# Routed expert rows scaled at eviction and added in memory, with the early down-weight halves placed anew

### Which function is being tuned?

```python
hid = hidden_states + attn_out
x2 = rmsnorm(hid, ln2_w).reshape(-1, h)
probs = jax.nn.softmax(x2 @ gate_w.T, axis=-1)
top_w, top_i = jax.lax.top_k(probs, TOPK)
top_w = top_w / jnp.sum(top_w, axis=-1, keepdims=True)
wfull = jnp.sum(jax.nn.one_hot(top_i, E) * top_w[..., None], axis=1)
gu = jnp.einsum('th,eih->tei', x2, w1)
act = silu(gu[..., :I]) * gu[..., I:]
down = jnp.einsum('tei,ehi->teh', act, w2)
routed = jnp.einsum('te,teh->th', wfull, down)
shared = (silu(sg) * su) @ sh_down_w.T
return hid + (routed + shared).reshape(b, s, h)
...
x = x + jnp.tanh(g_ffn[1]) * ffn(layernorm(x))
```

### Which lines change?

Routed rows are now multiplied by their token's weight when ScalarE copies them out of PSUM. For that a scattered row carries the 16 weights of its token and its token number (288 columns in place of 272), and the routing no longer works out which choice an expert is. `ytab` becomes three tables of one row for each token, set to zero beforehand; block r is added into table r mod 3 by an adding scatter, which waits until the scatter of block r - 3 has landed. The end loads three tables and adds them to `xs` on VectorE alone. Of the seven early down-weight low halves, GpSimd makes five, all ahead of its scatters of batch 2, and VectorE the other two. One of the three fills of `xtab` and the zeroing of `ytab` are issued two masks later in the cross attention.

```diff
-XROW = D + E1
-YROWS = B * S * TOPK
+XROW = D + 2 * E1
+CHAINS = 3
+YROWS = B * S + P
...
-        DN_EARLY, DN_IN_D, DN_FIRST = 7, 7, 7
+        DN_EARLY, DN_IN_D, DN_FIRST = 7, 7, 5
...
+        def added(r):
+            return A_ROWS[r % CHAINS] + 16 * (r // CHAINS + 1)
...
+        YIN_AT = (3840, 8352, 39936)
+        YORDER = [r % CHAINS for r in range(BLOCKS - CHAINS, BLOCKS)]
+        YPARTS = [(c, 0, T) for c in YORDER[:-1]] + [(YORDER[-1], 0, T // 2), (YORDER[-1], T // 2, T)]
...
@@ SP, in the loop over masks @@
+                if t == 3:
+                    n = PADS - 1
+                    sp.dma_start(xtab[P * PAD * n:P * PAD * n + P * PAD, :].rearrange("(a p) n -> p a n", p=P),
+                                 padrow[:, None, :].broadcast_to([P, PAD, XROW])).then_inc(ld["pad"], 16)
+                    for n in range(CHAINS):
+                        sp.dma_start(ytab[YROWS * n:YROWS * n + YROWS, :].rearrange("(a p) n -> p a n", p=P),
+                                     padrow[:, None, 0:D].broadcast_to([P, YROWS // P, D])).then_inc(ld["pad"], 16)
...
@@ SP, at the end @@
+            for part, (c, lo, hi) in enumerate(YPARTS):
+                sp.wait_ge(y_rows[c], added(BLOCKS - CHAINS + YORDER.index(c)))
+                rows = ytab[YROWS * c + P * lo:YROWS * c + P * hi, :].rearrange("(t p) n -> p t n", p=P)
+                sp.dma_start(yin(c, lo, hi), rows).then_inc(ld_y[part], 16)
+            for n in range(T // 2):
                 sp.wait_ge(e_out, n + 1)
-                sp.dma_start(out[:, t, :], xs[:, t, :]).then_inc(st_out, 16)
+                sp.dma_start(out[:, 2 * n:2 * n + 2, :], xs[:, 2 * n:2 * n + 2, :]).then_inc(st_out, 16)
...
@@ GpSimd @@
                         if b == B - 2:
-                            for s in range(4):
+                            for s in range(DN_FIRST):
                                 dn_lo(s)
                         scatter_rows(b)
-                if k == JOB["E", TB * (B - 2) + TB - 1]:
-                    for s in range(4, DN_IN_D):
-                        dn_lo(s)
...
                 pool.wait_ge(e_yr, r + 1)
+                if r >= CHAINS:
+                    pool.wait_ge(y_rows[r % CHAINS], added(r - CHAINS))
                 nc.gpsimd.indirect_dma_start(
                     ytab, bass.IndirectOffsetOnAxis(ap=dstI[:, r:r + 1], axis=0), yb[:, r % XB, :],
-                    None).then_inc(y_rows[r % XB], 16)
-            for t in PSUM:
-                pool.wait_ge(e_ys, S_ORDER["S", t] + 1)
-            for n, (part, t) in enumerate(POOL_SUMS):
-                ...
-                nc.gpsimd.tensor_tensor(xs[:, t, :], xs[:, t, :], yin(part, t), ALU.add).then_inc(e_pool_side, 1)
+                    None, compute_op=ALU.add).then_inc(y_rows[r % CHAINS], 16)
...
@@ VectorE: e_rank (four operations go), e_weights, e_chosen (goes) @@
-                step(V.tensor_tensor(eq[:, :, :, :], vv[:, :, None, :].broadcast_to([P, TB, TOPK, E1]),
-                                     m8[:, :, 0:TOPK, None].broadcast_to([P, TB, TOPK, E1]), ALU.is_equal))
-                step(V.tensor_tensor(eqk ...))
-                step(V.tensor_reduce(krow ...))
-                V.tensor_tensor(xrow[:, :, D:XROW], krow[:, :, :], ...)
...
-                run(V.tensor_tensor(wts[:, :, :], w, mx8[:, :, 10:11].broadcast_to([P, TB, E1]), ALU.mult))
+                run(V.tensor_tensor(xrow[:, :, D:D + E1], w, mx8[:, :, 10:11].broadcast_to([P, TB, E1]), ALU.mult))
+                run(V.tensor_copy(xrow[:, :, D + E1:XROW],
+                                  tokn[:, TB * b:TB * b + TB, None].broadcast_to([P, TB, E1])))
...
+                if i - 1 in SPLIT_AT and SPLIT_AT[i - 1][0] == "dn" and SPLIT_AT[i - 1][1] >= DN_FIRST:
+                    dn_lo(SPLIT_AT[i - 1][1])
...
+            def combine(part, lo, hi):
+                dve.wait_ge(ld_y[part], 16)
+                settle()
+                dve.wait_ge(e_ys, S_ORDER["S", hi - 1] + 1)
+                ins = V.tensor_tensor(xs[:, lo:hi, :], xs[:, lo:hi, :], yin(YPARTS[part][0], lo, hi), ALU.add)
+                run(ins) if part < CHAINS - 1 else ins.then_inc(e_out, 1)
...
                 if n == 4:
                     e_route(B - 1)
-                if n == UNITS_N - 3:
                     e_weights(B - 1)
-                    e_chosen(B - 1)
...
+                if n == UNITS_N:
+                    combine(0, 0, HEAD)
+                if n == UNITS_N + 1:
+                    combine(1, 0, HEAD)
+            for part in range(CHAINS - 1):
+                combine(part, HEAD, T)
+            for t in range(0, T, 2):
+                combine(CHAINS - 1 + 2 * t // T, t, t + 2)
...
@@ ScalarE, expert_out @@
                 if r >= XB:
-                    act.wait_ge(y_rows[r % XB], A_ROWS[r % XB] + 16 * (r // XB))
+                    act.wait_ge(y_rows[(r - XB) % CHAINS], added(r - XB))
                 A.activation(yb[:, r % XB, :], bank[6 + SUM["R", r] % 2][:, 0:D], ACT.Copy,
-                             scale=YSCALE).then_inc(e_yr, 1)
+                             scale=wrow[:, r:r + 1]).then_inc(e_yr, 1)
...
-            for part, t in POOL_SUMS:
-                act.wait_ge(ld_y[part], 16)
-                A.activation(yin(part, t), yin(part, t), ACT.Copy, scale=ws[:, t, k:k + 1]).then_inc(e_act_side, 1)
```

More of the change, by code:

```diff
@@ L137, in flamingo @@
         xg = arm[:, 0:XB * XROW].rearrange("p (r n) -> p r n", r=XB)
-        yb = arm[:, 1088:1088 + XB * D].rearrange("p (r n) -> p r n", r=XB)
+        yb = arm[:, XB * XROW:XB * XROW + XB * D].rearrange("p (r n) -> p r n", r=XB)
         xgT = arm[:, 41984:43008].bitcast(fp16).rearrange("p (r l n) -> p r l n", r=XB, l=2)
@@ L274, in flamingo @@
         kb, kbs = sb("kb", [P, T, E1], bf16), sb("kbs", [P, B, E1], bf16)
-        wts, m8 = sb("wts", [P, 2, E1]), sb("m8", [P, 2, 8])
+        m8 = sb("m8", [P, 2, 8])
         vv = sb("vv", [P, 2, E1])
-        eq = front[:, 2304:2432].rearrange("p (u k e) -> p u k e", u=2, k=TOPK)
         rowsI = sb("rowsI", [P, T, TOPK], i32)
-        ws = sb("ws", [P, T, TOPK])
-        iota16, eob, tok4, jcol = sb("iota16", [P, E1]), sb("eob", [P, E1], bf16), sb("tok4", [P, T]), sb("jcol", [P, 1])
-        eqk, krow = front[:, 2432:2560].rearrange("p (u k e) -> p u k e", u=2, k=TOPK), sb("krow", [P, 2, E1])
+        iota16, eob, tokn, jcol = sb("iota16", [P, E1]), sb("eob", [P, E1], bf16), sb("tokn", [P, T]), sb("jcol", [P, 1])
         tables = [arm[:, 11776 + 48 * k:11776 + 48 * k + 48] for k in range(5)]
-        ejf, dstf, ejI, rbI, dstI = tables[0], tables[1], *(w.bitcast(i32) for w in tables[2:])
-        pcol, spare, tgy = sb("pcol", [P, 8]), sb("spare", [P, XB]), sb("tgy", [P, 1])
+        ejf, wrow, ejI, rbI, dstI = tables[0], tables[1], *(w.bitcast(i32) for w in tables[2:])
+        pcol, spare, tgy = sb("pcol", [P, 8]), sb("spare", [P, 1]), sb("tgy", [P, 1])
         junk = sb("junk", [P, E1])
@@ L287, in flamingo @@
         xtab = nc.dram_tensor("xtab", (E1 * RANKS + P, XROW), f32, kind="Internal").ap()
-        ytab = nc.dram_tensor("ytab", (YROWS + XB * P, D), f32, kind="Internal").ap()
+        ytab = nc.dram_tensor("ytab", (CHAINS * YROWS, D), f32, kind="Internal").ap()
         wqo = hid[:, 0:4, :].rearrange("p (k c) n -> p k c n", k=2)
@@ L395, in flamingo @@
         SUM = {key: n for n, key in enumerate(SUMS)}
-        PSUM, VSUM = (0, 1, 2), range(3, T)
-        POOL_SUMS = [(part, t) for part in range(TOPK) for t in PSUM]
+        def added(r):
+            return A_ROWS[r % CHAINS] + 16 * (r // CHAINS + 1)
         ACT_SIDE = {key: 1 + n for n, key in enumerate(
             [key for b in range(B - 1) for key in [(kind, TB * b + u) for kind in ("hi", "hs") for u in range(TB)]
-             + [("exp", b)]] + [("exp", B - 1)] + [(kind, T - TB + u) for kind in ("hi", "hs") for u in range(TB)]
-            + [("ys", *key) for key in POOL_SUMS])}
+             + [("exp", b)]] + [("exp", B - 1)] + [(kind, T - TB + u) for kind in ("hi", "hs") for u in range(TB)])}
         POOL_SIDE = {key: 1 + n for n, key in enumerate(
-            [(kind, TB * b + u) for b in range(B) for kind in ("lo", "xs") for u in range(TB)]
-            + [("sum", *key) for key in POOL_SUMS])}
+            [(kind, TB * b + u) for b in range(B) for kind in ("lo", "xs") for u in range(TB)])}
         XT2 = {key[:2]: 1 + n for n, key in enumerate([key for key in VO_ORDER if key[0] == "T"])}
@@ L417, in flamingo, with yin @@
         S_ORDER = {key: n for n, key in enumerate(key for key in SUMS if key[0] == "S")}
[L419 to L424, removed]
+        YIN_AT = (3840, 8352, 39936)
+        YORDER = [r % CHAINS for r in range(BLOCKS - CHAINS, BLOCKS)]
+        YPARTS = [(c, 0, T) for c in YORDER[:-1]] + [(YORDER[-1], 0, T // 2), (YORDER[-1], T // 2, T)]
+        def yin(c, lo, hi):
+            return arm[:, YIN_AT[c] + D * lo:YIN_AT[c] + D * hi].rearrange("p (t n) -> p t n", n=D)
         MISC = {}
@@ L500, in _ @@
```

(75 more changed lines are left out.)

### What does the profiler show before the change?

How to read it: one execution, slowest core, us unless ns; L and a number is a source line. 1 busy time by engine, 2 the same in 40 slices (tenths; PEclk the granted TensorE clock), 3 DMA queues, 4 the chain that set the end, 5 groups by cost and what they waited for, 6 DMA issues and landing times. The chain is left out here.

```text
span 775.2 us, 15801 instructions
## 1 busy us (share of the span) xinstructions
PE 633.3 (82%) x4745; PEld 489.6 (63%) x4745; DVE 623.9 (80%) x2267; ACT 449.1 (58%) x1107; POOL 174.8 (23%) x216
## 2 busy tenths in 40 slices
PE   3778356898788793779999999999998689999990
PEld 2555223676667681557878778877896467577760
DVE  6769569999997886867888889888878378988877
ACT  1842124887778772546666565665577227765642
POOL 4423311111000010100011041104024431544435
PEclk9979756999999995989999999999999889999995
DMA  9601289900200025000011121112110223344455
GB/s 325 237 29 35 67 265 350 334 9 9 109 15 8 2 109 216 28 1 2 15 28 43 41 86 42 43 28 85 54 42 30 92 88 105 114 128 129 133 171 170
DMA packets 50157, 74.02 MB, mean 95 GB/s; under 512 B 5212, under 2 KB 42044, under 8 KB 48924
## 3 DMA queue, kind: packets, MB, share of 16 engines
q1 hardware_dynamic: 43644, 59.09, 24.0%
q0 software_dynamic: 4560, 12.72, 4.6%
q10 hardware_dynamic: 1872, 1.21, 0.5%
HBM read 39.44 MB, written 33.56 MB: 94 GB/s over the span
## 5 line engine op out<-in xcount | busy, mean ns | idle before, releaser
L657 POOL TENSOR_TENSOR rstd<-powin,nhalf 128x1 f32<-128x1 f32 x51 | 38.1, 751 | 338.3 <-DVE powin L724 270.9
L2091 PE MATMUL bank<-arm 128*128 128x256 f16 x768 | 95.5, 275 | 2.3 <-DVE arm L1142 2.3
L1473 ACT COPY arm<-bank 128x512 f32<-128x512 f32 (+5 forms) x135 | 70.8, 565 | 44.2 <-PE bank L1855 31.1
L2091 PEld LDWEIGHTS bank<-arm 128*128 128x128 f16 x768 | 75.6, 99 | 18.8 <-issue 3.3
L1723 ACT ACTIVATE armW<-bank 128x512 f16<-128x512 f32 x64 | 38.0, 594 | 67.3 <-PE bank L2091 67.2
L2315 PE MATMUL bank<-arm 128*128 (+1 forms) x378 | 68.1, 317 | 0.8
L1549 ACT ACTIVATE arm<-arm,nmC 128x256 f32<-128x256 f32 x128 | 57.2, 505 | 10.9 <-DVE nmC L989 10.1
L1995 PE MATMUL bank<-arm 128*68 128x128 f32 x512 | 61.8, 275 | 0.6 <-ACT arm L1473 0.6
L1995 PEld LDWEIGHTS bank<-arm 128*68 128x68 f32 x512 | 58.0, 142 | 2.5 <-issue 1.2
L690 POOL DMA_INDIRECT ytab<-arm x47 | 45.2, 961 | 63.7 <-ACT arm L1775 63.7
L2249 PE MATMUL bank<-arm 128*128 128x256 f16 x384 | 53.8, 278 | 3.1 <-issue 3.0
(11 more groups left out here) (295 smaller groups left out, 1579.7 us busy)
## 6 DMA issues: line engine op xcount, KB each, us to landing
xtab<-hid SPq DMA_DIRECT2D x3, 5848.0 KB, 36.3
arm<-in_w_moe SPq DMA_DIRECT2D x25, 256.0 KB, 2.7
arm<-xtab SPq DMA_DIRECT2D x47, 136.0 KB, 2.1
arm<-ytab SPq DMA_DIRECT2D x3, 1024.0 KB, 6.8
arm<-in_kwT SPq DMA_DIRECT2D x1, 2048.0 KB, 8.7
arm<-in_qwT SPq DMA_DIRECT2D x1, 2048.0 KB, 8.1
arm<-in_vwT SPq DMA_DIRECT2D x1, 2048.0 KB, 8.1
arm<-in_owT SPq DMA_DIRECT2D x1, 1536.0 KB, 6.6
```

Source lines behind the costliest of these rows:

```text
L1473: A.copy(dst, src).then_inc(s, 1)
L2091: last = M(bank[g % 2][:, S * k:S * k + S], split_piece(kind, q)[:, w_, 512 * i + HD * at:512 * i + HD * at + HD], xT2[:, x_, i, S * b:S * ...
```

### How fast was the old version?

| | |
|---|---|
| median of 3 runs | 777.39 us (775.07 to 779.87) |
| profiled execution, its own time | 777.61 us |
| its span in the trace | 775.2 us |
| PE busy | 633.3 us (82%) |
| DVE busy | 623.9 us (80%) |
| ACT busy | 449.1 us (58%) |
| POOL busy | 174.8 us (23%) |
| HBM read and written | 39.44 MB and 33.56 MB |

### What did the forecast say?

Gains were expected at the attention stage's end and in the tail, with TensorE busy nearly throughout between them. The terms 3.5 + 7 + 1, about 11 us, gave 766 us, range 757 to 776.

### Did it help?

| | before | after |
|---|---|---|
| median | 777.76 us (775.07 to 779.87, 4 runs) | 766.75 us (765.05 to 767.18, 4 runs) |
| profiled execution, its own time | 777.61 us | 766.33 us |
| its span | 775.2 us | 764.5 us |

A forecast was written before the change was run, and what follows sets the result against it.

The forecast's parts named there:

- the end of the attention stage: End of the attention stage: half 4 ahead of GpSimd's scatters, halves 5 and 6 on VectorE, bring 3 to 4 us back.
- the shorter routing: Routing on VectorE: the small operations dropped from it bring perhaps 1 us.
- the tail: Tail: 3 MB loaded, not four times 1 MB, only the last table's adds behind the last load; end near 768, 7 us saved.
- The wait of ScalarE behind GpSimd's scatters: End of attention stage: ScalarE stood 3.25 us awaiting half 5 before weight 6; TensorE then waited 3.72 us for VectorE.
- the last load: Tail: leaves near 757, lands near 763, then two adds of at most 2.6 us and a store of some 2.5 us.
- The chains of three: Routed blocks: an adding scatter waits for the one three before it, so it has about 6.5 us to land.
- The other side of the forecast: Routed blocks: at 8 us per adding scatter, chains take 123 us, not 99.5; kernel near 790 us; slower by over 1%: 0.12.

### Why the prediction held, and which of its terms did not

**The outcome.** The kernel went from 777.76 to 766.75 us (ratio 0.9866, 0.9832 to 0.9900), where 766 us with a range of 757 to 776 had been forecast. That the total came so near is partly luck, for two mis-sized terms cancelled: the end of the attention stage had been put at 3 to 4 us with 1 us for the shorter routing, and the traces show 6.95 us up to the first routed block; the tail had been put at 7 us and gave 3.8. The main cause is the end of the attention stage: TensorE gets from its last query product to the first routed block in 40.0 us in place of 46.05, because its wait of 3.72 us there has become 1.08 us and less of its work runs at the low clock. It takes two edits together, the new placement of the down-weight halves and the shorter routing on VectorE: with the one or the other taken back the kernel took 771.7 or 771.6 us.

**The wait of ScalarE behind GpSimd's scatters: right but for the half that it named, and worth more than its length.** The forecast saw ScalarE idle for 3.25 us because GpSimd made low half 5 of the down-weights only after eight scatters, and TensorE idle for 3.72 us behind it, and expected 3 to 4 us back. The half waited for is 4: ScalarE went on at 606.14, when the first of the two halves that GpSimd began at 604.88 was done. So what frees ScalarE is half 4 ahead of the scatters; what the move of halves 5 and 6 to VectorE adds, no run shows. After the change that wait of TensorE is 1.08 us. With three of the seven halves put back on GpSimd behind the scatters and nothing else altered in the changed kernel, both waits came back (3.12 and 3.61 us) and it took 771.74 us, 5.0 us more (5.7 us by the ratios, each to the kernel before on its own chip).

**The clock is the larger part of it.** The 226 TensorE instructions between the last query product and the first routed block were busy for 34.52 us before and 30.93 us after; idle time makes up only 2.46 of the 6.05 us. Two stretches of 2 us, from the view of stretches, the first of the kernel before (sum of the span, busy PE, PEld, DVE, ACT, POOL, then the granted clock), in its second stretch of low clock:

```profile
...
620.00:622.00 2.00, 2.00 (x12) 1.75 (x10) 0.87 (x3) 0.31 (x1) 0.00 (x0) 0.50 0.45 121
...
```

and two of the kernel after, at the end of its only one and behind it:

```profile
...
612.00:614.00 2.00, 2.00 (x8) 1.23 (x9) 0.42 (x1) 0.00 (x0) 0.00 (x0) 0.50 0.47 132
...
616.00:618.00 2.00, 2.00 (x18) 1.66 (x18) 0.48 (x3) 0.44 (x3) 0.00 (x0) 1.00 0.46 131
...
```

TensorE is busy throughout in all of them, at 0.50 and at 1.00, that is 1.2 and 2.4 GHz. Before, the clock was down at two places: near 608 to 612 us (0.58 and 0.57 in two stretches of 2 us), where TensorE had just idled for 3.72 us, and from about 618 to 626 us, behind 4 us of the thinly filled first shared units in which it was busy for 1.89 us. After, it was down only from about 612 to 615 us, behind 4 us with 1.90 us busy. The forecast had no term for this. The Trainium skill, in "TensorE: Matmul & The Clock Gate", Part 1, gives the gate two states, 1.2 GHz when idle and 2.4 GHz when busy, and states that activity releases the throttle. The trace agrees in the levels (0.50 and 1.00).

**The routing operations on VectorE: mis-sized, 1 us forecast, 4.9 us lost with them back.** The forecast gave the shorter routing perhaps 1 us and named no wait behind it. With six operations put back as unused work in each of three batches, the changed kernel took 771.62 us. Of the 5.5 us by which its trace is longer, 1.5 us lie ahead of the attention stage, where the edit does nothing; 1.6 us are lost by the last query product (292.2 us after the first, against 290.6), and 2.4 us behind it, again with the clock down (0.92 in place of 0.96). The shorter routing and the placement are worth little without each other. The new placement alone, in the kernel before, took 775.32 us against 776.78, not told from nothing (ratio 0.9980, 0.9954 to 1.0007), though its trace is 3.5 us shorter in the stretch behind the last query product. There the wait for ScalarE is gone, but TensorE waits 1.07 us for VectorE instead, and its clock falls all the same. The whole change without the placement took 771.74 us, 5.0 us less than the 776.78; its tail, 20.8 us from the start of the last scatter to the end in place of 24.1, makes up 3.3 of that, so by estimate under 2 us are left for the shorter routing without the placement, not far from the 1 us forecast.

**What stays open.** Where the clock falls is not settled by the waits alone. With the same operations put back in one batch only, the last routed within the stage, TensorE idled 1.9 us more than in the changed kernel and yet kept the full clock through the whole stretch, also behind the 4 us from 610 us on, in which it was busy for 1.90 us; the kernel took 766.62 us, the same as without them. With the operations in three batches TensorE's waits for VectorE at the end of the stage are the same to 0.01 us (five, the longest 1.08 us), but the 226 instructions were busy for 32.10 us at 0.92 in place of 29.72 us at 1.00. Why the clock fell in the one and not in the other, no run shows. So a wait of 1 us in this stretch cannot be priced by its length, and the 4.9 and 5.0 us of the two parts are not shares of one sum: each is what is lost when it alone is missing.

**The tail: right in kind, 3.8 us for 7.** The forecast took the last load to leave some 6 us after the last scatter, as before (6.5 us). It leaves 8.2 us after it. With scatters that overwrite, the rest unchanged, it leaves 6.8 us after: the adding costs 1.4 us there, and that term was missing. Behind the load the forecast had the path wrong and the length nearly right: it counted 6 us to the landing, two adds and a store, 11 us in all, and it is 12.1. Nobody waited for the last load: VectorE waited for the second table until 754.80 and then had rows of all three tables to add, six adds of 4.06 us from 757.09. The last add ended at 761.15, 8.75 us after that load's start, where the forecast had 8.6; from there to the end it took 3.35 us, where 2.5 us had been put for the store. The fourth megabyte that is no longer loaded brought next to nothing: with one more loaded again, ahead of the last table, the kernel took 767.00 us, 0.25 us more. What shortened the tail, by the traces, is the work after the loads: from the last load's start to the end it took 17.6 us before, with sixteen weighted adds on VectorE (10.44 us from 760.28) beside twelve on GpSimd, and takes 12.1 us now. No run put the weighted adds back.

**The chains of three: right that they would hold, by a small margin.** The other side of the forecast was an adding scatter that needs more to land than the 6.5 us which three blocks leave it, until the next scatter into the same one of the three tables is due. A scatter of the tail took 3.74 us from its start to the release of the load that waited for it (740.47 to 744.21 us), against 2.4 us for one that overwrites (742.83 to 745.24 us). In the routed blocks landing took longer: the eight scatters for which GpSimd had to wait started 6.2 to 7.5 us after the one before in their table (661.89 after 654.42, for one). GpSimd waited 3.8 us in all, and the 47 scatters still start within 99.1 us, against 99.5 before. That a later accumulating transfer must wait for the earlier one's semaphore where both touch the same bytes is what the Trainium skill states in "DMA: Bandwidth & Descriptors", Rules for kernel authors; no run here tried to leave the wait out.

### What carries over to other kernels?

Where a stage runs out and the next one is thinly filled, a wait on TensorE can cost its length and the low clock of the work behind it, and here equal waits cost it in one run and not in another; compare the busy time of the same instructions in both traces before counting waits. Small operations of a helper should be priced in the stretch where TensorE waits for that helper, and two repairs of one chain should be tried together as well as alone. In a tail, ask which of bytes, adds and landing ends last; a megabyte more or less brought next to nothing here, where it hid behind a scatter that had yet to land and behind VectorE's adds.

### What did the runs show of the hardware?

- A scatter of 128 rows of 1 KB that adds in memory held GpSimd for 1547 ns, one that overwrites 958 ns; start to release of a waiting load was 3.74 against 2.4 us in the tail.
- In the routed blocks (640 to 742 us) the DMA engines' busy share rose from 0.39 to 0.77 while the bytes moved stayed at 120 GB/s; TensorE's work there took no longer.
- The same 226 TensorE instructions were busy for 34.52 us at a mean granted clock of 0.89, 30.93 us at 0.96, and 29.72 us at 1.00.
- A VectorE TENSOR_SCALAR of 128x128 took 1.06 us when it started 0.18 us after a GpSimd subtraction of 88x512 (1.15 us), and 0.29 us for the next head (the new placement alone in the kernel before).
- One VectorE add of 128x1536 took 1.76 us, 1.15 ns a column; sixteen weighted adds of 128x256 had taken 10.44 us, 2.55 ns a column.
